# A 16-head attention divided in the transposed layout, with each head's sum in 16 rows

## The edit

V is laid out in blocks of 48 columns for two neighbouring heads: 16 columns of the even head, 16 ones, 16 columns of the odd head. The 32 columns from 0 give the even head's output and 16 copies of its sum, the 32 columns from 16 give 16 copies of the odd head's sum and its output. For a pair of quads (even and odd) ScalarE copies the even result twice, scaled by a mask of rows, VectorE adds the odd result with the masks exchanged (one tile of outputs, one of sums), exchanges the halves of each group of 32 rows of the sums, takes the reciprocal and multiplies. The result is already transposed as the projection wants it. The turns of every quad, the turn of the whole output and their copies go. Some buffers move.

```diff
-VW = HD + 1
-VP = HM * VW + HD
+VP = 3 * HD * (HM // 2)
...
-            def copy_sums(H, Q):
+            def part_out(H, Q):
+
                 H.W.full(a, Q, SUMS)
-                H.W.copy(a.activation(H.OTq[:, Q % 2, :], H.W.ps(SUMS)[:, 0, :], ACT.Copy), SUMS)
+                if Q // 2 >= len(H.part):
+                    H.W.out(a, Q - 2 * len(H.part) + 1, SUMS)
+                to = H.part_of(Q)
+                a.activation(to[:, 0, :], H.W.ps(SUMS)[:, 0, :], ACT.Copy, scale=even[:, 0:1]).then_inc(part_ok, 1)
+                H.W.copy(a.activation(to[:, 1, :], H.W.ps(SUMS)[:, 0, :], ACT.Copy, scale=odd[:, 0:1]), SUMS)
...
                     for g in range(4):
-                        hd = 8 * (Q % NQ // 2) + 2 * g + Q % 2
-                        ins = mm(H.W.ps(SUMS)[32 * g:32 * g + 32, 0, :], H.V[Q // NQ % 2][:, m, hd * VW:hd * VW + 32],
+                        c0 = 3 * HD * (4 * (Q % NQ // 2) + g) + HD * (Q % 2)
+                        ins = mm(H.W.ps(SUMS)[32 * g:32 * g + 32, 0, :], H.V[Q // NQ % 2][:, m, c0:c0 + 32],
...
-            def turn_back(H, Q):
-
-                H.W.out(pe, Q, SUMS)
-                H.W.free(pe, Q, BACK)
-                for t in range(T2):
-                    ins = pe.transpose(H.W.ps(BACK)[:, t, 0:P], H.OTq[:, Q % 2, t * P:(t + 1) * P], ident[:])
-                H.W.fill(ins, BACK)
...
                     if route and i == 1:
-
-                        WA.out(pe, 4 * (b - 2) + 3, BACK)
-                        turn(FA, b - 2, OMT, On)
-                    if route and i == 2:
-                        FA.out(pe, b - 2, OMT)
+                        pe.wait_ge(o_ok, HA.pair(4 * (b - 2) + 3) + 1)
                         lin(FA, b - 2, PROJ, nT, wom)
...
-            def head_out(H, Q):
-
-                H.W.full(v, Q, BACK)
-                sums = H.W.ps(BACK)[:, :, 0:P].rearrange("p t (g n) -> p t g n", n=32)
-                v.reciprocal(rrq[:], sums[:, :, :, HD]).then_inc(inv_m, 1)
-                v.wait_ge(inv_m, H.before + Q + 1)
-                j, e = Q % NQ // 2, Q % 2
-                for t in range(T2):
-                    o = On[:, t, P * j:P * j + P].rearrange("p (g two n) -> p g two n", two=2, n=HD)[:, :, e, :]
-                    ins = v.tensor_tensor(o, sums[:, t, :, 0:HD], rrq[:, t, :].unsqueeze(2).broadcast_to([P, 4, HD]), ALU.mult)
-                H.W.copy(ins, BACK)
+            def pair_out(H, Q):
+
+                n, part, o = H.pair(Q), H.part_of(Q), H.oT_of(Q)[:, Q % NQ // 2, :]
+                H.W.full(v, Q, SUMS)
+                H.W.out(v, Q - 1, SUMS)
+                ps = H.W.ps(SUMS)[:, 0, :]
+                need(v, o_ok, n)
+                v.scalar_tensor_tensor(H.sums, ps, even[:, 0:1], part[:, 1, :], ALU.mult, ALU.add).then_inc(swapped, 1)
+                H.W.copy(v.scalar_tensor_tensor(o, ps, odd[:, 0:1], part[:, 0, :], ALU.mult, ALU.add), SUMS)
+                v.wait_ge(swapped, 2 * n + 1)
+                v.stream_shuffle(H.sums, H.sums, [HD + k for k in range(HD)] + list(range(HD))).then_inc(swapped, 1)
+                v.wait_ge(swapped, 2 * n + 2)
+                v.reciprocal(H.sums, H.sums).then_inc(inv_m, 1)
+                v.wait_ge(inv_m, n + 1)
+                H.W.out(v, Q, SUMS)
+                v.tensor_tensor(o, o, H.sums, ALU.mult).then_inc(o_ok, 1)
...
                 if heads:
                     max_whole(q + 3)
                     add_max(HA, q + 3)
-                    head_out(HA, q + 1)
-                    head_out(HA, q + 2)
+                    pair_out(HA, q + 1)
...
                 if quad(Q):
                     add_max(HC, Q)
-                if quad(Q - 2):
-                    head_out(HC, Q - 2)
+                if quad(Q - 2) and Q % 2 == 1:
+                    pair_out(HC, Q - 2)
```

More of the change, by code:

```diff
@@ L143, in build, with by_head @@
         KTo = act_tile("KTo")
-        VmP = sb("VmP", [P, T2, HM * VW + HD])
-        Vmh = VmP[:, :, 0:HM * VW].rearrange("p t (h w) -> p t h w", w=VW)
+        VmP = sb("VmP", [P, T2, VP])
+        def by_head(v):
+            return v.rearrange("p t (h b n) -> p t h b n", b=3, n=HD)
+        Vmh = by_head(VmP[:])
         nmp = [sb("nmp_e", [P, T2, P])[:], sb("nmp_o", [P, T2, P])[:]]
@@ L155, in build @@
         rrx = sb("rrx", [P, T2])
-        rrq = sb("rrq", [P, T2, NQ])
         W1s = QT[:].rearrange("p h n -> p (h n)").rearrange("p (t f) -> p t f", t=D2)
@@ L166, in build @@
         VL = [w1[:, 4 + i].rearrange("p t n -> p (t n)")[:, 0:T2 * VP].rearrange("p (t n) -> p t n", t=T2) for i in range(2)]
-        def by_head(v):
-            return v[:, :, 0:HM * VW].rearrange("p t (h w) -> p t h w", w=VW)
         Vh = by_head(VL[0])
@@ L173, in build @@
         QA = [probs[2][:, 0, :], probs[2][:, 1, :]]
-        OTq0, OTq1 = nT, w3[:, 0, :, 0:S]
-        oT = w3[:, 1, :, 0:S]
+        part0, part1 = [On[:]], [w3[:, 0, :, 0:S], w3[:, 6, :, 0:S]]
+        oT0, oT1 = [nT[:]], [w3[:, 1, :, 0:S], w3[:, 5, :, 0:S]]
+        sums0, sums1 = sb("sums0", [P, S]), w3[:, 7, 0, 0:S]
         r5 = w3[:, 2, :, 0:S]
@@ L180, in build @@
         b1s = sb("b1s", [P, FT1])
-        b2s = sb("b2s", [P, D])
+        b2s = KT
         hF = wo0[:].rearrange("p h n -> p (h n)").rearrange("p (f n) -> p f n", n=S)
@@ L246, in build @@
         Kst = [k.rearrange("p (j n) -> p j n", j=2) for k in k_at]
-        zero = spare0[:, 2 * S + 2 * T2 * VP:2 * S + 2 * T2 * VP + D]
+        zero = spare1[:, T2 * VP + 4 * S:T2 * VP + 4 * S + D]
         kv_src = [xT, cT, x]
@@ L255, in build @@
         yf = sb("yf", [P, B * T2 * 2])
-        ymul = sb("ymul", [P, B * T2, 2, E])
+        ymul = V[:].rearrange("p t n -> p (t n)").rearrange("p (a k e) -> p a k e", k=2, e=E)
         xg = [x[:, 0, :], x[:, 1, :]]
@@ L302, in build @@
         m_exp = sem("m_exp")
+        part_ok = sem("part_ok")
+        swapped = sem("swapped")
+        o_ok = sem("o_ok")
         l1_const = sem("l1_const")
@@ L306, in build @@
         x_inv = sem("x_inv")
-        v_ones = sem("v_ones")
         x1_ok = sem("x1_ok")
@@ L427, in n @@
                 return self.at[c, i]
-        TURN, SUMS, BACK = 0, 1, 3
+        TURN, SUMS = 0, 1
         AV = 10
-        (ATT, P0, P1, P2, P3, X1T, P4, CTXW, XSC, OMT, PROJ, XTU, XATT, N2T, LOGIT, N1T, QM, KM, RANK) = range(10, 29)
+        (ATT, P0, P1, P2, P3, X1T, P4, CTXW, XSC, PROJ, XTU, XATT, N2T, LOGIT, N1T, QM, KM, RANK) = range(10, 28)
         VM = 30
@@ L442, in fills0 @@
                 q = 4 * (b - 1)
-                if has(b - 2):
-                    w.append((q - 1, BACK))
                 if has(b):
@@ L452, in fills0 @@
                     w.append((b - 1, VM))
-                for c, i in ((b - 1, XSC), (b - 2, OMT), (b - 2, PROJ), (b - 1, XTU), (b - 1, XATT), (b - 2, N2T),
+                for c, i in ((b - 1, XSC), (b - 2, PROJ), (b - 1, XTU), (b - 1, XATT), (b - 2, N2T),
                              (b - 2, LOGIT), (b - 1, N1T), (b - 1, QM), (b - 1, KM), (b - 2, RANK),
@@ L461, in fills0 @@
                 if has(b - 1):
-                    w += [(q, TURN), (q + 1, TURN), (q, SUMS), (q + 2, TURN), (q, BACK), (q + 1, SUMS), (q + 3, TURN),
-                          (q + 1, BACK), (q + 2, SUMS), (q + 2, BACK), (q + 3, SUMS)]
+                    w += [(q, TURN), (q + 1, TURN), (q, SUMS), (q + 2, TURN), (q + 1, SUMS), (q + 3, TURN),
+                          (q + 2, SUMS), (q + 3, SUMS)]
             return w, f
@@ L472, in chain_of @@
             return FA if 4 <= n < 8 else WA
-        (X3T, ROUTE, Q1H, V1, SSM, O1T, PROJ1, K0H, UP3, X5T) = range(0, 20, 2)
+        (X3T, ROUTE, Q1H, V1, SSM, PROJ1, K0H, UP3, X5T) = range(0, 18, 2)
         (K1H, DOWN1, UP0, UP1, UP2, X4T, Q0H, DOWN0) = range(1, 17, 2)
@@ L490, in fills1 @@
                              (b + 1, SSM), (b - 2, UP0),
-                             (b - 1, O1T), (b - 2, UP(b - 2, 1)), (b - 1, PROJ1), (b - 2, UP2),
+                             (b - 2, UP(b - 2, 1)), (b - 1, PROJ1), (b - 2, UP2),
                              (b + 1, X4T), (b - 2, UP3), (b + 1, Q0H), (b - 1, X5T), (b - 2, DOWN0)):
@@ L497, in build, with __init__, pair, part_of @@
         FC = Listed(F_BANK, f_filled, f_copied, fills1(), FA.end)
-        WC = Work(W_BANK, w_filled, w_copied, (1, 2), WA.end)
+        WC = Work(W_BANK, w_filled, w_copied, (1, 1), WA.end)
         class Heads:
[L502 to L506, removed]
+            def __init__(self, W, V, ring, part, oT, sums, before):
+                self.W, self.V, self.ring, self.part, self.oT, self.sums, self.before = W, V, ring, part, oT, sums, before
+            def pair(self, Q):
+                return (self.before + Q) // 2
+            def part_of(self, Q):
+                return self.part[Q // 2 % len(self.part)]
+            def oT_of(self, Q):
+                return self.oT[Q // NQ % len(self.oT)]
+        HA = Heads(WA, (VmP[:], VmP[:]), ring0, part0, oT0, sums0[:], 0)
+        HC = Heads(WC, VL, ring1, part1, oT1, sums1, QUADS)
```

(73 more changed lines are left out.)

## The program it belongs to

```python
# layer 0, inside _L0_ffn_ref
q = (x @ wq.T).reshape(B, S, 16, 16)          # k, v likewise
scores = jnp.einsum('bqhd,bkhd->bhqk', q, k) * scale
probs = jax.nn.softmax(scores, axis=-1)
out = jnp.einsum('bhqk,bkhd->bqhd', probs, v).reshape(B, S, H)
return out @ wo.T
# layer 1, _L1_xattn_ref
energy = jnp.einsum('nqhd,nkhd->nhqk', q, k)
energy = jnp.where(mask == 0, jnp.float32(-1e+20), energy)
attn = jax.nn.softmax(energy / np.sqrt(D), axis=3)
out = jnp.einsum('nhqk,nkhd->nqhd', attn, v).reshape(N, L, E)
return out @ Wo + bo
```

## Baseline

| | |
|---|---|
| time, median of 3 runs | 1260.62 us (1259.4 to 1260.74) |
| profiled execution, time / span | 1260.69 us / 1258.9 us |
| PE busy | 1154.1 us (92%), 7306 matmuls |
| DVE busy | 601.0 us (48%) |
| ACT busy | 511.5 us (41%) |
| 150 to 230 us (layer 0): PE / DVE / ACT busy | 77.39 / 43.36 / 36.96 us of 80 |
| 1060 to 1110 us (layer 1): PE / DVE / ACT busy | 48.03 / 34.47 / 25.65 us of 50 |

### Profiler output for the unedited kernel

The page is one execution under the profiler, slowest core; times in us unless marked ns, Lnnn a source line. Parts: engine busy times, 40 slices in busy tenths (PEclk is TensorE's granted clock), DMA queues, the critical chain, the costliest instruction groups (busy, mean ns, idle before and its releaser), DMA issues. The chain is left out here.

```text
span 1258.9 us, 20831 instructions
## 1 busy us (share of the span) xinstructions
PE 1154.1 (92%) x7306; PEld 835.9 (66%) x7306; DVE 601.0 (48%) x2148; ACT 511.5 (41%) x1297; POOL 194.5 (15%) x261
## 2 busy tenths in 40 slices
PE   7999999999999999987799999995688999999986
PEld 6777777777777777674555655663455666667765
DVE  3254646555454646553511111113566666676531
ACT  4345545353445445324122222221254545554641
POOL 0101121211211211310100000003322132321010
PEclk9999999999999999999799999998688999999999
DMA  6202011020202011035311111112111333233222
GB/s 214 76 1 76 14 32 66 26 76 26 76 18 76 27 59 43 18 120 191 114 40 51 42 47 45 44 46 65 46 48 35 98 111 110 61 99 98 76 89 88
DMA packets 56056, 84.60 MB, mean 67 GB/s; under 512 B 9619, under 2 KB 38675, under 8 KB 54803
## 3 DMA queue, kind: packets, MB, share of 16 engines
q1 hardware_dynamic: 52882, 74.87, 18.4%
q0 software_dynamic: 3072, 8.39, 2.1%
HBM read 62.69 MB, written 20.55 MB: 66 GB/s over the span
## 5 line engine op out<-in xcount | busy, mean ns | idle before, releaser
L1085 PE MATMUL bank<-s_w,s_tT 128*128 x312 | 142.1, 599 | 0.6 <-ACT s_tT L979 0.6
L1006 ACT ACTIVATE s_w<-bank,s_mcol 128x256 f32<-128x256 f32 x256 | 96.9, 489 | 52.0 <-PE bank L1085 51.6
L1972 DVE CUSTOM_DVE_ANT_0 s_w<-bank,s_ki 128x256 f32<-128x256 f32 x256 | 90.6, 419 | 18.8 <-PE bank L1085 18.7
L1085 PEld LDWEIGHTS bank<-s_w,s_tT 128*128 128x128 f32 x312 | 56.9, 193 | 57.9 <-issue 57.9
L837 ACT ACTIVATE s_probs<-bank,s_nmax 128x256 f32<-128x256 f32 x128 | 59.4, 470 | 83.1 <-DVE s_nmax L1794 83.1
L1085 PE MATMUL bank<-s_xT,s_wq 128*128 128x256 f32 x336 | 83.9, 392 | 5.9 <-DMA s_xT<-in_cT 2.6
L1085 PEld LDWEIGHTS bank<-s_xT,s_wq 128*128 128x128 f32 x336 | 62.3, 195 | 17.4 <-issue 3.6
L1085 PE MATMUL bank<-s_probsT,s_V 128*128 128x256 f32 x256 | 68.5, 391 | 2.5 <-ACT s_probsT L909 1.4
L1085 PE MATMUL bank<-s_KT,s_QT 128*128 128x256 f32 x256 | 66.6, 384 | 1.1 <-ACT s_probs L837 1.1
L1794 DVE TENSOR_REDUCE s_nmax<-bank 128x2 f32<-128x512 f32 x64 | 44.1, 689 | 42.3 <-PE bank L1085 41.7
L1085 PE MATMUL bank<-s_wo,s_OT 128*128 128x256 f32 x256 | 60.4, 385 | 0.7 <-ACT s_OT L913 0.7
(11 more groups left out here) (298 smaller groups left out, 2339.5 us busy)
## 6 DMA issues: line engine op xcount, KB each, us to landing
s_w<-in_w SPq DMA_DIRECT2D x24, 512.0 KB, 5.6
s_x<-rows_by_expert SPq DMA_DIRECT2D x39, 128.0 KB, 2.0
expert_out<-s_nT SPq DMA_DIRECT2D x39, 128.0 KB, 1.7
s_QT<-in_W SPq DMA_DIRECT2D x16, 256.0 KB, 3.3
s_OT<-in_W SPq DMA_DIRECT2D x4, 1024.0 KB, 6.2
s_w<-in_W SPq DMA_DIRECT2D x16, 256.0 KB, 3.1
s_w<-in_W SPq DMA_DIRECT2D x4, 1024.0 KB, 6.4
s_cT<-in_cT SPq DMA_DIRECT2D x14, 256.0 KB, 3.0
```

The costliest lines, as they stand in the source:

```text
L1006: ins = a.activation(ring1[4 * (Q % 2) + g][:, t, :], hs_ps[g][:, t, :], ACT.Exp, bias=mcol[:, c, t:t + 1])
L1085: return pe.matmul(o, l, rh, start=(k == 0), stop=(k == n - 1))
L1972: ins = v.tensor_tensor_reduce(junk[g][:, t, :], hs_ps[g][:, t, :], mask1[:], -1.0, BIG, ALU.add, ALU.min, nmp[Q % 2][:, t, 32 * g + spare ...
```

## Measured

New time over old: 1.0279, so slower.

The changed kernel takes 1296.14 us (median of 3 runs, 1293.27 to 1296.97) against 1260.62 us: slower by 2.8%, a ratio of 1.0279 with a 95% interval of 1.0258 to 1.0300. The profiled execution has a span of 1294.4 us against 1258.9 us.

The account below looks back on a forecast made before the run. TensorE is busy over 90% of the time where the change acts, but its short waits on VectorE were taken to decide. 1260.6 us plus 41 (38 second layer, about 3 first) gave 1302 us, range 1262 to 1322.

Parts of the forecast that it names:

- The reciprocal's price: On VectorE, 128x256 reciprocal: near 6.5 ns for each further element, some 1.8 us, a pair about 3.7 us with its waits.
- The turns' worth: On TensorE, 192 removed turns: at most about 40 us of busy time, some 25 us where they overlap their neighbours.
- The two places in layer 1: Where VectorE sets the pace: 2.0 us lost before a last maximum, 3.1 us added before the normalised row, each batch.
- about 0.5 us for turns removed elsewhere: Second layer, each batch: turns removed elsewhere take about 0.5 us off the loss, leaving 4.7 us.
- 8 batches at 4.7 us: Second layer: each of its 8 batches loses 4.7 us, 38 us in all.
- Layer 0: First layer: one pair fits VectorE idle time, the other's delay nearly offsets turns and one ScalarE copy; about +3 us.
- The rival: Reciprocal costs 0.42 us, windows absorb a 2.4 us pair, TensorE's 25 us partly come through: 1250 us; faster by over 0.2%: 0.13.

## Looking back

### Why the prediction was right

**The outcome and its cause.** The kernel became 2.8% slower, 1296.14 us against 1260.62, because the division moved from 64 short divisions of about 0.6 us to 32 pairs of 3.5 us on VectorE, half of that one reciprocal of 1.753 us, at places where VectorE's order of work sets the pace of TensorE. With a plain pass of 0.43 us in the reciprocal's place and everything else of the change kept, the kernel took 1260.36 us, the time of the kernel before. Without the shuffle, the reciprocal and the last product it took 1239.91 us. So the whole division costs 56 us, 35.8 of them by the reciprocal's length, and the turns taken off TensorE give back about 20. With only the division's work added to the kernel before, in layer 1 at the same places and with nobody waiting for its results, it took 1287.68 us. Forecast were 1302 us, range 1262 to 1322.

**The reciprocal's price: right in size.** It was extended from two small reciprocals, 157 ns at 2 columns and 200 ns at 8, to some 1.8 us at 256 columns; it took 1.753 us, 4.1 times the 0.425 us of a product of that size. The working took 6.5 ns for each further element, while its two rows give (200 - 157) / 6 or 7.2 ns, which would have made 2.0 us; that 6.5 came nearer to the measured 6.3 ns is luck. A first look that counts passes and gives each of them the same price would have been 1.3 us short a pair. That was worth 35.8 us of time. It equals the net loss of 35.5 us only because the other steps of the division cost about what the turns gave. The Trainium skill, "VectorE: DVE Perf Modes", section "First, the fixed hardware budget", says that the reciprocal is an iterative division with a repeat count of 8. The trace agrees as far as it shows a high price for each element, (1753 - 157) / 254 or 6.3 ns, against 1.1 ns of a plain pass with two inputs ((425 - 140) / 254, from the 128x256 product and a 128x2 subtraction of 140 ns).

**The turns' worth: right within a fifth.** Some 25 us were forecast for 128 turns of sums and 64 of outputs. With the change kept and the division's three steps left out, the kernel took 1239.91 us, 20 us under the kernel before: 15.1 us in layer 0 and 6.6 us in layer 1 by the profiles. Some of this is VectorE's, which then has 0.3 us less for each pair. In full bodies of layer 1 the turns gave almost nothing (40.9 us a body without the division against 41.1 before). There TensorE waited 1.24 us for VectorE's normalised row at the start of a body, against 0.95 us before, so part of what it saved may have gone into that wait; this was not tested.

**The two places in layer 1: right in place and size.** Layer 1 runs in bodies of four windows, one for each quad, and two pairs of a batch fall into each body. One pair stands ahead of a sum and the maxima of the next quad on VectorE, where VectorE had 1.1 us of slack; 2.0 us were forecast as lost. The other stands ahead of the combining of the experts' outputs, from which the normalised row comes that TensorE waits for. VectorE had no slack there, and 3.1 us were forecast. Between the turns of maxima around the first, 11.82 us passed against 9.60 before, +2.2 us. From the turn before the pair to the turn of the normalised row at the second, 9.15 us passed against 6.25 us, +2.9 us. Position more than amount makes this price: with the same arithmetic, but in layer 1 the last three steps of a pair behind the maxima of the next quad, where VectorE otherwise stands idle, the kernel took 1272.92 us, 23 us less, and a full body took 41.7 us (125.2 us for three).

**The step that failed: "about 0.5 us for turns removed elsewhere", and 8 batches at 4.7 us.** The forecast took 0.5 us off the loss at the two places and charged the rest, 4.7 us, to all 8 batches of layer 1. (2.0 and 3.1 less 0.5 are 4.6, and 37 us in all; 4.7 and 38 were written.) Nothing was taken off elsewhere; the stretch behind the first place, from its turn of maxima to the next, became longer, 11.30 us against 10.40 us. The stretches show the clock there. The kernel before, 1072.6 to 1077.8 us:

```profile
1072.60:1077.80 5.20, 5.20 (x37) 4.17 (x36) 2.39 (x9) 3.86 (x10) 1.27 (x2) 1.00 0.09 22
```

and the changed kernel, 1092 to 1098 us:

```profile
1092.00:1098.00 6.00, 5.85 (x27) 4.24 (x28) 1.65 (x9) 3.13 (x8) 1.18 (x2) 0.72 0.05 13
```

TensorE had waited 1.05 us for the maxima at 1091 us and a further 0.15 us at 1093 us. Then the granted clock averaged 0.72 over the stretch; from 1094 to 1097 us it was 0.50, the lower level of 1.2 GHz. Eight 128x256 matmuls that take 1.89 us at 2.4 GHz took 2.80 us there. The Trainium skill, "TensorE: Matmul & The Clock Gate", section "What's actually happening", says that a clock gate moves between these two levels by how busy TensorE has been. The trace agrees in the two levels. It does not show that a wait of this length always brings a fall: in the kernel with the division behind the maxima the clock stayed at 1.00 after a wait of 1.11 us:

```profile
1084.10:1095.70 11.60, 10.49 (x85) 7.70 (x83) 8.81 (x31) 5.97 (x15) 2.25 (x3) 1.00 0.12 34
```

Over the three full bodies from 1058.9 us a body so costs 6.4 us (47.5 against 41.1), not 4.7. The forecast had no term for the clock. Against the kernel with the division behind the maxima, which has the same 916 matmuls in three bodies and a clock of 0.99, TensorE is busy 10.5 us longer and idle 6.7 us longer over three bodies, so by this comparison the lower clock is worth some 3.5 us of a full body. But not every batch costs as much as a full body. From body to body, counted from its first turn of maxima, layer 1 became longer by 1.1, 5.6, 4.2, 4.7, 6.5, 6.6 and 3.2 us, and by 0.3 us from there to the end. A body's cost was forecast too low and the number of bodies that pay it in full too high. That these two errors have opposite signs is luck: 32.2 us were measured for layer 1, 38 forecast. That makes most of the distance from 1302 to 1296 us.

**Layer 0: right in its sum, by luck in part.** Forecast was +3 us, the pair at the head of the first phase against what turns and a copy give back; measured +3.3 us. The parts were not given numbers of their own, and both are large: without the division 15.1 us are gained, and the division takes 18.4 us. That they nearly cancel was forecast without a sum of rows. The second pair of a batch did fit into idle time: it ended at 254.6 us and VectorE then stood idle for 6.46 us. The first did not. Timeline of the changed kernel, 261 to 268 us:

```profile
262.96 1.75 DVE L1650 RECIPROCAL s_sums<-s_sums 128x256 f32<-128x256 f32 x1
264.75 0.42 DVE L1653 TENSOR_TENSOR s_nT<-s_nT,s_sums 128x256 f32<-128x256 f32 x1
...
265.23 1.99 PE L1087 MATMUL bank<-s_wom,s_nT 128*128 128x256 f32 x8 [1.59 <-DVE s_nT L1653]
...
266.57 0.62 DVE L1786 TENSOR_SCALAR s_probs<-s_probs,s_rr 128x256 f32<-128x256 f32 x2
...
267.92 0.60 PE L1215 MATMUL bank<-s_ident,s_probs 128*128 128x128 f32 x4
```

TensorE waits 1.59 us for the pair before the projection, and the first probabilities are scaled at 266.57 us, 2.3 us later than in the kernel before (264.28), of which 0.4 us were there already ahead of the pair (first maxima at 261.09 against 260.67).

**The rival.** A reciprocal at 0.42 us with its delay absorbed was to give 1250 us. With such a pass in its place 1260.36 us were measured: even then the pair is not absorbed, and the kernel is no faster than before. In the profile of that kernel TensorE still waited 2.51 us for the normalised row at the start of a body (0.95 before, 3.85 in the changed kernel).

**Left open.** No run shows which pattern of waits and matmuls makes the clock fall. With the division behind the maxima the bodies that fill layer 1 are still 8.4 us longer than before; 6.3 us of it is busy time of TensorE at a granted clock of 0.82 against 0.89, and why it was lower was not tried.

### What to carry to other kernels

Work taken off the busiest engine paid 15.1 us here in layer 0 but only 0.2 us a body in full bodies of layer 1, where TensorE already waited for VectorE. Before moving such work, find in the timeline the steps of the receiving engine that the busy one waits for, and count how much slack stands ahead of each. Price every new operation by its own kind and by elements, not by passes: here each sum stood once before the change and 16 times after it, so the reciprocals had 16 times the elements, and a reciprocal of 128x256 took four times as long as a product (1753 against 425 ns). If such a step must be there, issue it behind the step that others wait for.

### What the runs showed of the hardware

A reciprocal of 128x256 f32 took 1753 ns in both layers, where a product took 425 ns, a shuffle of partitions within groups of 32 took 438 ns and a product out of PSUM with an addition 475 ns.

In layer 1 waits of TensorE of about 1 us were in some places followed by a lower clock. Between 1092 and 1098 us, right after a wait of 1.05 us, the granted clock averaged 0.72; in the kernel before the same work ran at 1.00. Over three full bodies it was 0.89 in the changed kernel, 0.96 before and 0.99 with the division behind the maxima. In that last kernel a wait of 1.11 us at 1085.7 us was followed by 10 us at 1.00, so the length of one wait does not decide. In the kernel before with the division's work added in layer 1 the wait at this place was 0.16 us, and from 1090.7 to 1101.1 us the same stretch took 10.40 us at a clock of 1.00, as before.
